# Attention and ternary feed-forward on eight cores: reordered first projections, maxima inside the last projection chunk, first output projection inside the last attention steps

## The edit

- First third of the projections: rows 4 and 5 get their statistics before the first rotary embeddings; the first values are projected right after the first keys; ScalarE and no longer VectorE casts the value weights; loads of rows and of the query weights are issued in another order.
- The first 24 maxima events (12 pieces, head by head; `NEARLY = 24`) are computed inside the last projection chunk, in a PSUM buffer of their own (`early`), so that the maxima of the first three units can be transposed there. The lead over the steps is now min(18, what was done early + half of the steps' work), and not 18 from the first step on. The matmul of the first two weight means, with the wait for their sums, moves from before the attention into its events.
- Attention: normalizing and storing the context of pairs 0 to 5 comes 9 steps later; the tail's normalizations stand 4 steps apart; the sums and abs sums shift by some slots.
- End of the attention: the context and the rows of the first tile are loaded just behind the last maxima (`LAST_FILL`), the first output projection is done in two halves between the last weighings, and VectorE does the first tile's two norms and quantization between its last normalizations. Buffers are laid out so that these tiles do not share memory with what is still in use.

```diff
 def abs_upto(slot):
-    return NABS * max(0, slot - 4) // 28
+    return min(NABS, NABS * max(0, slot - 4) // 26)
...
 def event_limits():
     upto = []
-    done, e, cost = 0.0, 0, 0.0
+    done, e = 0.0, NEARLY
+    cost = sum(width_of(p) for p, h, n in EVENTS[:e]) / 1024.0
+    cost0 = cost
     for x, (hp, u, i) in enumerate(STEPS):
-        goal = done + LEAD
+        goal = done + min(LEAD, cost0 + 0.5 * done)
...
-CTX_STEP = {FIRST_STEP[8 * hp + 8] + 19: hp for hp in range(7)}
-TAIL_STEP = {max(FIRST_STEP[57 + u] + 4, FIRST_STEP[56] + 40 + u): u
+CTX_STEP = {FIRST_STEP[8 * hp + 8] + (28 if hp < 6 else 19): hp
+            for hp in range(7)}
+TAIL_STEP = {max(FIRST_STEP[57 + u] + 4, FIRST_STEP[56] + 36 + 4 * u): u
              for u in range(7)}
...
+LAST_FILL = next(x for x in range(NX) if EVENT_UPTO[x] == NE)
+OUT_STEP = LAST_FILL + 5
+FRONT_STEP = OUT_STEP + 2
...
+            if x == LAST_FILL + 1:
+                tails = sum(1 for y in TAIL_STEP if y <= x)
+                e.wait_ge(d_cb, 16 * (7 + tails))
+                load_ctx(0)
+                load_ctx(1)
+                load_x1(0)
...
-        e.memset(mt[:], 0.0)
-        e.drain().then_inc(g_mt0, 1)
+        e.drain().then_inc(g_s1, 1)
...
-        e.wait_ge(g_mt0, 1)
-        load_summed(0)
         for x in range(NX):
+            if x == 2:
+                e.wait_ge(g_s1, 1)
+                load_summed(0)
...
+        def cast_v(m):
+            e.wait_ge(d_wc[m % 4], 16 * (m // 4 + 1))
+            e.activation(wvS[:, (m % 4) * 2048:(m % 4 + 1) * 2048],
+                         stage[m % 4], AF.Copy).then_inc(s_wv, 1)
...
+        stats_x(4)
+        stats_x(5)
         e.wait_ge(s_trg, 1)
...
         for j in range(4):
             rope(1, kq_index(1, j, False))
-            cast(4 + j)
-        for m in range(8, 12):
-            cast(m)
+            if j in (1, 2):
+                stats_x(7 + j)
+            cast(8 + j)
...
+        for j in range(4):
+            for k in range(6 * j, 6 * j + 4):
+                maximum(k)
+            rope(c, kq_index(c, j, False))
+            maximum(6 * j + 4)
+            maximum(6 * j + 5)
...
+            if x == FRONT_STEP:
+                e.wait_ge(g_ctx, 7)
+                front1(0)
+                front2(0)
+                front2_stats(0)
+            if x == FRONT_STEP + 4:
+                for n in range(64 - NM, 64):
+                    e.wait_ge(d_fold[n % NF], 16 * (n // NF + 1))
+                front3(0)
+                front3_quant(0)
...
-        for n in range(4, 8):
-            turn_x(n)
+        for j in range(4):
+            project_v(0, j)
+            turn_x(4 + j)
         e.wait_ge(s_xt, 8)
         for j in range(4):
             project_kq(1, j, False)
         for j in range(4):
-            project_v(0, j)
             project_kq(0, j, True)
...
-        e.wait_ge(v_acc, 1)
-        e.matmul(ob[:, 0:2], onesf[:], acc3[:, 0:2], start=True,
-                 stop=True).then_inc(t_thr, 1)
...
+        for j in range(4):
+            k = kq_index(c, j, False)
+            fill_maxima(6 * j)
+            fill_maxima(6 * j + 1)
+            e.wait_ge(v_kq, k - 1)
+            half_kq(c, j, False, 0)
+            fill_maxima(6 * j + 2)
+            fill_maxima(6 * j + 3)
+            half_kq(c, j, False, 1)
+            half_v(c, j, 0)
+            fill_maxima(6 * j + 4)
+            fill_maxima(6 * j + 5)
+            half_v(c, j, 1)
...
                 weigh(x - 3)
                 weigh(x - 2)
+                if x - 1 == OUT_STEP // 2 * 2:
+                    e.wait_ge(d_wo, 16)
+                    e.wait_ge(v_mx, NE)
+                    out_proj(0, (0,))
+                if x - 3 == OUT_STEP // 2 * 2:
+                    out_proj(0, (1,))
...
-        out_proj(0)
+        out_proj(1)
```

More of the change, by code:

```diff
@@ L82, in maxima_events @@
     pcs = maxima_pieces()
-    for t in range(0, len(pcs), 3):
+    for p in pcs[:NEARLY // 2]:
+        ev.append((p, 0, 1))
+        ev.append((p, 1, 1))
+    for t in range(NEARLY // 2, len(pcs), 3):
         p, q, r = pcs[t:t + 3]
@@ L145 @@
 SIGN_LOAD = {189 + 12 * k: k + 1 for k in range(31)}
-MEAN_EVENT = next(k for k in range(EVENT_UPTO[165], NE) if EVENTS[k][2] == 1)
+LAST_FILL = next(x for x in range(NX) if EVENT_UPTO[x] == NE)
+OUT_STEP = LAST_FILL + 5
+FRONT_STEP = OUT_STEP + 2
+MEAN_EVENT = [next(k for k in range(m, NE) if EVENTS[k][2] == 1)
+              for m in (NEARLY + 6, EVENT_UPTO[165])]
 def build_nc():
@@ L175, in build_nc @@
     vp = esP.enter_context(nc.psum_tensor("vp", [128, 1024], F32))
-    tp = esP.enter_context(nc.psum_tensor("tp", [128, 2048], BF16))
+    esT = ExitStack()
+    tp = esT.enter_context(nc.psum_tensor("tp", [128, 2048], BF16))
+    esT.close()
+    early = esP.enter_context(nc.psum_tensor("early", [128, 1024], F32))
     esP.close()
@@ L199, in build_nc @@
     cc = sbuf(es, "cc", [128, 4], F32)
+    pm = sbuf(es, "pm", [128, 2 * 32], F32)
+    bs1, bs2 = pm[:, 0:12], pm[:, 12:24]
+    mv1, mv2 = pm[:, 24:26], pm[:, 26:28]
+    rs1, rs2 = pm[:, 28:30], pm[:, 30:32]
+    qs, sgu = pm[:, 32:40], pm[:, 40:44]
+    warm = sbuf(es, "warm", [128, 1], F32)
     esK = ExitStack()
@@ L425, in store_v, with turn_maxima @@
             ).then_inc(d_vs[c % 2], 16)
+        def turn_maxima(n):
+            e.wait_ge(v_nm, n + 1)
+            if n >= NF:
+                e.wait_ge(t_qk, LAST_STEP[n - NF] + 1)
+            e.dma_start_transpose(
+                bass.AP(fold, (n % NF) * 256,
+                        [[NF * 256, 128], [128, 2], [1, 128]]),
+                mt[:, (n % NM) * 128:(n % NM + 1) * 128].bitcast(BF16)
+            ).then_inc(d_fold[n % NF], 16)
         for n in range(4):
@@ L438, in program_sync @@
             store_kq(0, j, False)
+        for n in range(8, 10):
+            e.wait_ge(s_xn, n - 3)
+            load_x(n)
         for j in range(4):
-            e.wait_ge(v_wc, 5 + j)
+            e.wait_ge(s_wv, j + 1)
             load_wc(wq_h, 8 + j, j)
-        for n in range(8, 12):
+        for n in range(10, 12):
             e.wait_ge(s_xn, n - 3)
@@ L446, in program_sync @@
             store_kq(1, j, False)
+        for n in range(12, 14):
+            e.wait_ge(s_xn, n - 3)
+            load_x(n)
+        store_v(0)
         for j in range(4):
             store_kq(0, j, True)
-        store_v(0)
-        for n in range(12, 18):
+        for n in range(14, 18):
             e.wait_ge(s_xn, n - 3)
@@ L458, in program_sync @@
                 store_kq(c, j, False)
+                if c == NCH - 1:
+                    for k in range(6 * j, 6 * j + 6):
+                        if k in ENDS_AT:
+                            turn_maxima(ENDS_AT[k])
                 if n < 32:
@@ L529, in store_tail, with load_ctx, load_x1 @@
                 ctb[:, u * 256:(u + 1) * 256]).then_inc(d_cb, 16)
+        def load_ctx(ti):
+            p = ti % 2
+            e.dma_start(
+                bass.AP(ctxS, p * 1024, [[2048, 128], [128, 8], [1, 128]]),
+                bass.AP(ctx_h, ti * 128, [[8 * NT, 128], [NT, 8], [1, 128]])
+            ).then_inc(d_ct[p], 16)
+        def load_x1(ti):
+            p = ti % 2
+            e.dma_start(xr[:, p * 1024:(p + 1) * 1024],
+                        x_h.ap()[x_rows(ti):x_rows(ti) + 128, :]
+                        ).then_inc(d_xr[p], 16)
         load_hp(1)
-        ev0 = 0
+        ev0 = NEARLY
         for x in range(NX):
@@ L568, in program_sync @@
             if i + 3 < 16:
+                if i == -1:
+                    e.wait_ge(d_cb, 16 * 15)
                 e.wait_ge(t_o, j + 1)
                 e.wait_ge(v_x1, j + 1)
-                load_tile(i + 3)
+                load_ctx(i + 3)
+                load_x1(i + 3)
             if j < 16:
@@ L812, in program_scalar @@
         norm_x(3)
+        e.wait_ge(v_red, 1)
+        e.activation(trg[:], red[:, 0:320], AF.Sin).then_inc(s_trg, 1)
+        e.activation(warm[:], cc[:, 0:1], AF.Exp)
         place_x(2)
         place_x(3)
-        e.wait_ge(v_red, 1)
-        e.activation(trg[:], red[:, 0:320], AF.Sin).then_inc(s_trg, 1)
         norm_x(4)
         norm_x(5)
[L819 to L824, removed]
+        for m in range(4, 8):
+            cast_v(m)
         for k in range(4):
             drain_v(k)
+            place_x(4 + k)
+            if k < 2:
+                norm_x(6 + k)
         norm_x(8)
         norm_x(9)
-        e.wait_ge(v_wc, 12)
+        e.wait_ge(v_wc, 8)
         load_abs(0)
@@ L1056, in program_vector, with sum_rows @@
[L1056 to L1070, removed]
+        def sum_rows(n):
+            if n == 0:
+                e.wait_ge(s_abs, NABS)
+                e.reduce_sum(acc3[:, 0:2], bass.AP(
+                    wsum, 0, [[NABS + NSUM, 128], [16, 2], [1, 16]]),
+                    axis=AX).then_inc(v_acc, 1)
+            else:
+                e.wait_ge(s_sum, NSUM)
+                e.reduce_sum(acc3[:, 2:3], wsum[:, NABS:NABS + NSUM],
```

(130 more changed lines are left out.)

171 lines of the change are left out of this document (53 added, 118 removed).

## The computation

```python
# x: (4, 4096, 1024); 16 heads of 64; inner width 4096
q, k, v = layernorm(x) @ wqkv            # q, k with a rotary embedding
ctx = softmax(q k^T / 8, causal) v
x = x + layernorm(ctx @ wo)
g = silu(bitlinear(layernorm(x), w_gate)); u = bitlinear(layernorm(x), w_up)
x = x + layernorm(bitlinear(g * u, w_down))
# bitlinear: rows quantized to +-127 by their largest value; weights rounded to
# -1, 0, 1 times the mean of their absolute values
```

## The kernel as it stood

| What | us |
|---|---|
| median of 3 runs (2067.36 to 2073.59) | 2073.25 |
| the profiled execution | 2080.66 |
| its span, slowest core (others from 2061.4) | 2079.1 |
| TensorE matmuls busy in it | 1852.5 (89%) |
| VectorE busy | 1408.8 (68%) |
| ScalarE busy | 998.7 (48%) |
| GpSimd busy | 839.1 (40%) |

### Its profile

How to read it: one execution, slowest core, us unless ns; L and a number is a source line. 1 busy time by engine, 2 the same in 40 slices (tenths; PEclk the granted TensorE clock), 3 DMA queues, 4 the chain that set the end, 5 groups by cost and what they waited for, 6 DMA issues and landing times.

```text
span 2079.1 us, 43436 instructions; the slowest of 8 cores (2061.4 to 2079.1 us)
## 1 busy us (share of the span) xinstructions
PE 1852.5 (89%) x15320; PEld 1003.4 (48%) x15364; DVE 1408.8 (68%) x1991; ACT 998.7 (48%) x1156; POOL 839.1 (40%) x614
## 2 busy tenths in 40 slices
PE   4879999689798999988989977699999999999997
PEld 2334444355555666655656644244444444444443
DVE  6747775688686888877878868256655666665553
ACT  3155554277676777777777765222122222221221
POOL 4425454575374768777877756100000000000000
PEclk9899999699999999999999998899999999999999
DMA  8588887544445252424343351122222222223111
GB/s 267 157 237 267 265 220 229 156 125 129 145 121 158 68 148 78 142 82 134 104 119 98 89 121 47 54 56 41 62 68 59 51 66 51 52 71 67 36 36 51
DMA packets 186522, 235.38 MB, mean 113 GB/s; under 512 B 127294, under 2 KB 149438, under 8 KB 177982
## 3 DMA queue, kind: packets, MB, share of 16 engines
q1 hardware_dynamic: 162236, 129.83, 23.5%
q10 hardware_dynamic: 13824, 67.12, 10.3%
q0 software_dynamic: 10256, 35.66, 6.3%
HBM read 175.70 MB, written 33.78 MB: 101 GB/s over the span
## 4 chain that ended last, share of the span: by engine, by line
PE 53%; POOLq 11%; issue 9%; POOL 9%; DVE 5%; DMA 5%; ACT 3%; DVEq 2%; ACTq 2%; SPq 0%
PE lp L1546 22%; PE dp L1560 11%; PE kqp L1312 6%; POOL wpn L686 5%; POOLq L688 5%; POOLq L693 4%; PE vp L1326 3%; POOL wdS L699 3%; DVE pm L1085 3%; PE mp L1400 2%; PE cp L1531 2%; DMA wsg<-wdt 2%; PE ob L1487 2%; PE st L1441 2%; ACT pT L888 1%
## 5 line engine op out<-in xcount | busy, mean ns | idle before, releaser
L888 ACT ACTIVATE pT<-st 128x1024 bf16<-128x1024 f32 x512 | 504.6, 1022 | 215.2 <-PE st L1452 161.9
L1085 DVE TENSOR_REDUCE pm<-mp 128x2 f32<-128x1024 f32 (+2 forms) x384 | 438.4, 1142 | 101.9 <-PE mp L1400 63.8
L1400 PE MATMUL mp<-kS,qS 64*128 64x512 bf16 (+3 forms) x1280 | 308.1, 360 | 73.9 <-DVE pm L1085 62.1
L1090 DVE TENSOR_REDUCE pm<-mp 128x1 f32<-128x512 f32 (+1 forms) x384 | 262.0, 682 | 78.5 <-PE mp L1400 40.8
L1441 PE MATMUL st<-fold,steps_s 64*128 64x512 bf16 (+1 forms) x1152 | 248.6, 374 | 50.2 <-ACT pT L888 33.4
L916 ACT ACTIVATE sgb<-lp,sgu 128x512 f32<-128x512 f32 x128 | 87.9, 687 | 412.1 <-PE lp L1546 412.1
L1546 PE MATMUL lp<-wgS,xqT 128*128 128x512 fp8e4 x1024 | 245.3, 383 | 10.0 <-DMA xqT<-xq_s 10.0
L735 POOL TENSOR_SCALAR rs<-mv 128x1 f32<-128x1 f32 x32 | 6.9, 215 | 602.7 <-DVE mv L1155 602.7
L1452 PE MATMUL st<-qS,kS 64*128 64x256 bf16 (+1 forms) x2304 | 247.0, 267 | 0.0
L1546 PE MATMUL lp<-wuS,xqT 128*128 128x512 fp8e4 x1024 | 244.5, 382 | 0.0
L1225 DVE SCALAR_TENSOR_TENSOR hbuf<-lp,sgu,sgb 128x512 f32<-128x512 f32 x128 | 96.1, 751 | 218.2 <-PE lp L1546 214.7
(11 more groups left out here) (141 smaller groups left out, 2593.3 us busy)
## 6 DMA issues: line engine op xcount, KB each, us to landing
wsg<-wdt ACTq DMA_DIRECT2D x64, 512.0 KB, 4.2
xin<-x SPq DMA_DIRECT2D x32, 512.0 KB, 9.7
wab<-wgt ACTq DMA_DIRECT2D x16, 1024.0 KB, 8.4
wab<-wut ACTq DMA_DIRECT2D x16, 1024.0 KB, 7.2
wst<-wgt POOLq DMA_DIRECT2D x32, 512.0 KB, 4.6
wst<-wut POOLq DMA_DIRECT2D x32, 512.0 KB, 4.6
kt<-ro SPq DMA_DIRECT2D x32, 256.0 KB, 6.6
vt<-vst SPq DMA_DIRECT2D x8, 1024.0 KB, 9.1
```

Source lines behind the costliest of these rows:

```text
L888: e.activation(pT[:, pb:pb + 1024], st[:, pa:pa + 1024], AF.Exp, scale=0.125).then_inc(s_exp, 1)
L1085: e.reduce_max(bass.AP(pm, po, [[64, 128], [8, 2]]), bass.AP(mp, 0, [[1536, 128], [512, 2], [1, wid]]), axis=AX).then_inc(v_mx, 1)
L1090: e.reduce_max(pm[:, po:po + 1], mp[:, 1024:1024 + wid], axis=AX).then_inc(v_mx, 1)
L1400: i = e.matmul(mp[:, o:o + w], qS[b][lo:hi, s * 128:(s + 1) * 128], kS[b][lo:hi, ko:ko + w], start=(hf == 0 or half == 1), stop=(not tail) ...
```

## Expected

TensorE was taken as the limit where the change acts, idle for other engines at three places. Terms 20 + 15 + 7 + 2 = 44 us off 2073, a little given back, made 2031 us, between 2013 and 2054.

## Timing with the edit

The edit saved 1.5% of the run time.

The changed kernel took 2042.23 us in the median of 5 runs, against 2073.59 us for the kernel before beside it. In some executions of any of these kernels the cores of one die, sometimes of both, run at a lower clock and the time is 3% to 10% longer, so such runs are left out in all that follows, and the medians of the others are 2038.66 us (3 runs) against 2073.25 us (3 runs), 34.6 us less. The ratio, taken over all of these runs and not from the two medians, is 0.9847, with a 95% interval from 0.9815 to 0.9879, so 25 to 38 us less.

A forecast was written before the change was run, and what follows sets the result against it.

The forecast's parts named there:

- the turn: From projections to attention: early events and shorter lead fill TensorE's 19 us idle and slow clock; 15 us off.
- the start: Projections, 50 to 150 us: earlier statistics, four casts off VectorE and earlier loads take 7 us off.
- the end: End of the attention, last context's evacuation to gate and up: 30 us of stores, loads, norms, transpose; 20 us off.
- The moved steps: Within the attention: the moved normalizations may give 2 us.
- The way to the other side: First pairs: maxima run out of lead, scores wait for VectorE and transposing DMAs; costs 50 us, 2080 us; slower 0.04.

## Review

### Why the prediction held in its time and missed two of its terms

The prediction took four terms of together 44 us off 2073 us, gave 2 us back, and said 2031 us, between 2013 and 2054 us. Measured were 2038.7 us, 35 us less than before (by the medians of all runs 2042.23 us, 31 us less). Direction and range held. The sum came near partly by luck, because two misses partly cancel: the turn gave 7 to 10 us less than was said, the start 5 to 9 us more.

**The main cause.** The kernel is faster because TensorE stands idle for less time at two places, between the attention's last step and gate and up, and in the first part of the projections, and because of a smaller wait between them, ahead of the first maxima. With the attention's end put back as it was, the changed kernel took 2054.6 us instead of 2038.7 us. With the projections' start put back it took 2054.4 us. With the early maxima, the shorter lead and the waits of the turn put back it took 2043.7 us, but 2038.1 us with the early maxima and the lead alone put back. In the mean of the eight cores' spans, where the parts can be added with less scatter, the end is worth 19.8 us, the start 11.7 us and the turn 8.0 us. Their sum is 39.5 us, and the change measured 37.4 us (2026.8 against 2064.2 us, the mean of two sets of runs of the kernel before, which differ by 1.8 us).

**The end: 20 us were said, 16 to 20 us measured.** It was said that the way from the last evacuation over the first output projection, two norms and a transpose to gate, 30 us, shrinks by 20 us. From before to after it shrinks from 30.3 to 12.8 us. What remains is not only the second output projection. In the changed kernel's trace the quantized rows are ready at 1292.3 us, and their transposing DMA is issued at 1297.51 us, since SyncE first waits until VectorE has normalized the last context, stores it and issues loads. It lands after 6.69 us; with the end put back it needs 3.08 us. Whether issuing this DMA ahead of the last context's store would win these us was not tried. The last pair takes 123.8 us with the overlap and 121.0 us without, a difference within the spread of the cores.

**The turn: 15 us were said, about 5 to 8 us measured. This is the step that failed**, in the words "The 24 early events and the shorter lead fill this". ScalarE's 33.0 us of waiting, TensorE's 19 us of idle time and its clock of 0.65 were taken as time to be won. The first exponential does come 39 us earlier. But the maxima have to be computed in any order, and the 24 events made the last projection chunk 7 us longer. The rest of the gain went in gaps of the first pair. With the 24 events taken out of the last chunk and the lead of 18 put back, the kernel was as fast (2038.1 against 2038.7 us), although all those maxima again stand in a pile ahead of the first scores: TensorE's granted clock is 0.50 from 360 to 380 us there (slowest core), and TensorE is busy 10.87 of 20 us, paced by VectorE:

```profile
340.00:360.00 20.00, 15.12 (x84) 6.83 (x82) 10.98 (x20) 3.77 (x6) 6.29 (x6) 0.82 0.27 83
360.00:380.00 20.00, 10.87 (x52) 3.53 (x54) 16.13 (x25) 0.00 (x0) 8.46 (x4) 0.50 0.93 250
380.00:400.00 20.00, 18.37 (x237) 12.47 (x234) 15.41 (x23) 13.84 (x18) 14.76 (x8) 0.91 0.32 87
```

VectorE is busy 16.13 of 20 us while TensorE runs at half clock. From the end of the seventh projection chunk to the end of the first pair TensorE's clock is low for 30.7 us in this kernel and for 15.8 us in the changed one (means of the cores), yet the stretch takes 171.8 and 172.3 us. This doesn't show the low clock to be free, since the changed kernel loses about 5 us in the same stretch to other gaps, which come later:

```profile
340.00:360.00 20.00, 17.82 (x108) 7.62 (x109) 13.50 (x21) 7.94 (x11) 5.75 (x5) 1.00 0.13 43
360.00:380.00 20.00, 15.17 (x173) 9.63 (x175) 14.95 (x26) 9.45 (x12) 4.12 (x3) 0.91 0.77 193
380.00:400.00 20.00, 10.97 (x119) 6.37 (x117) 11.52 (x16) 7.02 (x9) 13.46 (x8) 0.83 0.64 194
```

From 380 to 400 us TensorE and VectorE are both hardly more than half busy, where the kernel without early maxima has them at 18.37 and 15.41 us. A transposing DMA of the maxima was issued behind the load of the second pair's keys, queries and values and took 15.6 us to land. With that load moved to step 20 it took at most 3.3 us, and the first pair ended 4.9 us earlier, measured from the end of chunk 7. So without this collision the early maxima and the short lead are worth about 4 us in this stretch (167.4 against 171.8 us), still far from 15 us. A second gap was not tested by a run: in the changed kernel ScalarE stops 6.2 us after its first exponentials until the projections' stores have landed. What the turn did win, 5.6 us in the median, is the wait for the absolute sums and for the projections' stores ahead of the first maxima. The prediction had named the wait for the sums in half a sentence. The two were put back together; the trace with both put back shows VectorE waiting 5.7 us for GpSimd's signal that closes the projections.

**The start: 7 us were said, 12 to 16 us measured.** The mechanism was right as a whole (earlier statistics, casts off VectorE, earlier loads), the size too small. The waits were named as those for normalized rows, rotary sums and loads. In the kernel before TensorE waits 6.9 us for normalized rows from 50 to 150 us, and the largest wait is that for ScalarE to place the transposed rows:

```profile
PE kqp L1312 <- ACT xT L781: 14.2, 2, 12.4
```

In the changed kernel this one is 4.6 us (slowest core of each). TensorE's idle time was taken too low, and its clock was not counted. Worked out from the traces as means of the cores, in the first 150 us TensorE is busy 101.1 us with the start put back and 111.2 us in the changed kernel, so 10 us of idle time are gone. Of its busy time 14.9 us against 6.9 us are at the lower clock; as that is half speed, 8 us less of it are worth about 4 us by this estimate. The seventh chunk ends 12.3 us earlier. About 5 us of that are given back up to the end of the first pair (166.8 us with the start put back, 172.3 us in the changed kernel), and the later stages add some again; the two traces differ by 9.3 us in the end. With the start put back the clock is 0.83 from 50 to 150 us on the slowest core, in the changed kernel it is 1.00 and 0.97. The Trainium skill, "TensorE: Matmul & The Clock Gate", part 1, says that the clock has two levels, 1.2 and 2.4 GHz, and falls to the lower when TensorE was idle. The traces agree: with the start put back TensorE waits 13.6 us for transposed rows until 139.45 us, and from 130 to 140 us its granted clock is 0.50:

```profile
130.00:140.00 10.00, 0.55 (x2) 0.29 (x3) 2.99 (x6) 6.04 (x7) 2.09 (x6) 0.50 0.76 220
```

Over the first 100 us TensorE is at the lower level for 17.1 us in the kernel before and for 3.8 us in the changed one, as the mean of the eight cores.

**The moved steps: 2 us were said.** From before to after pairs 2 to 8 take 6.3 us less. That has not been isolated and stays open. The three parts put back already account for the whole change, which leaves little. On the other hand all seven traces with the moved steps have 786.0 to 788.9 us there, against 793.6 us in the only trace of the kernel before, whose mean span is 5 us above that of its other runs.

**The way to the other side** (the lead runs out, and the scores wait for maxima and transposes) did occur, in small: 5.5 to 12.1 us of waits for transposes on the four cores looked at (0, 2, 4 and 6). With the load that delays the transposes moved away, these waits fell to 1.2 to 4.3 us and the stretch by 4.9 us, so it cost about 3 to 5 us and not 50 us. With the lead of 18 put back and the load left where it was, they were 2.5 to 6.2 us on the eight cores, so the short lead is only a part of it. That the lead had grown enough after the first units is a likely reason for the small cost, and it is not shown.

### What to carry to other kernels

An idle time on the page is worth something only if the limit of that stage shrinks with it. Before counting it, ask which work must still be done on the two busiest engines between two fixed milestones, and compare those milestones, not the first instruction of the next stage. A low clock of TensorE can cost time only in what it does at that clock: at the turn VectorE was busy 16.13 of 20 us beside it and set much of the pace. No run here separates the clock from the idle time that comes with it. When a stage's start is moved ahead, look at what the DMA queue will be doing at the new time: a small transfer that is on the path should be issued ahead of a large one that isn't needed yet.

### What the runs showed of the hardware that was not expected

A transposing DMA of 64 KB took 2.3 to 3.3 us from issue to landing where no load of the next pair stood ahead of it, and 15.6 us behind such a load of 2.5 MB issued by the same engine (core 0, 350 to 400 us). The cores of one program, which don't talk to each other, differ by 20 us in their spans in the changed kernel and by 35 us with the start put back (2018.4 to 2053.7 us). The metric is the slowest, so the start was worth 15.8 us there and 11.7 us in the mean.
